# Second layer of a two-layer graph network: s1 rows copied earlier, first six steps in halves, last two steps by row tiles, last norm in three groups

**Profile.** How to read it: one execution, slowest core, us unless ns; L and a number is a source line. 1 busy time by engine, 2 the same in 40 slices (tenths; PEclk the granted TensorE clock), 3 DMA queues, 4 the chain that set the end, 5 groups by cost and what they waited for, 6 DMA issues and landing times.

```text
span 474.2 us, 12537 instructions; the slowest of 8 cores (472.0 to 474.2 us)
## 1 busy us (share of the span) xinstructions
PE 436.3 (92%) x5323; PEld 321.6 (68%) x5339; DVE 400.1 (84%) x692; ACT 314.8 (66%) x391; POOL 348.4 (73%) x291
## 2 busy tenths in 40 slices
PE   6998999999999989999988999988977989999994
PEld 3564767777776766786766776757843877787883
DVE  2455889999998989899999899999988899998734
ACT  2336768886755958766949655655677687868671
POOL 1333778899798799889899788987764565656791
PEclk9899999999999999999999999999998999999999
DMA  7898500743001020401310101001010000000022
GB/s 159 182 148 141 84 2 1 118 63 47 1 3 46 1 46 3 100 14 46 46 26 1 46 3 46 1 1 47 1 46 2 1 0 1 2 1 0 1 87 92
DMA packets 17255, 19.67 MB, mean 41 GB/s; under 512 B 1328, under 2 KB 15664, under 8 KB 17200
## 3 DMA queue, kind: packets, MB, share of 16 engines
q0 software_dynamic: 7488, 8.39, 12.4%
q1 hardware_dynamic: 9168, 9.97, 7.3%
q10 hardware_dynamic: 544, 0.52, 0.4%
HBM read 23.07 MB, written 2.10 MB: 53 GB/s over the span
## 4 chain that ended last, share of the span: by engine, by line
PE 56%; DVE 22%; POOL 8%; ACT 7%; issue 5%; POOLq 0%; DVEq 0%; ACTq 0%
PE R L1451 9%; PE S L1420 9%; DVE probs L951 9%; PE S L1372 5%; POOL prest L538 5%; PE S L1577 5%; PE S L1578 5%; PE S L1579 5%; PE R L1372 5%; PE R L1447 3%; ACT probs L704 3%; PE R L1448 2%; PE R L1449 2%; PE R L1556 2%; DVE st L990 2%
## 5 line engine op out<-in xcount | busy, mean ns | idle before, releaser
L538 POOL TENSOR_TENSOR prest<-probs 128x1024 f16<-128x1024 f32 x96 | 182.8, 1918 | 40.2 <-ACT probs L704 39.9
L704 ACT ACTIVATE probs<-probs,lift 128x1024 f32<-128x1024 f32 x128 | 145.5, 1148 | 80.1 <-DVE probs L951 79.7
L951 DVE SCALAR_TENSOR_TENSOR probs<-S,limit 128x1024 f32<-128x1024 f32 x128 | 151.3, 1215 | 2.1 <-PE S L1420 1.8
L1420 PE MATMUL S<-Q,K 64*128 64x512 f16 x768 | 96.3, 378 | 10.1 <-DVE probs L951 8.8
L1447 PE MATMUL R<-V,probs 128*128 128x65 f16 x768 | 100.7, 194 | 3.7 <-DVE osb L978 1.6
L1447 PEld LDWEIGHTS R<-V,probs 128*128 128x128 bf16 x768 | 83.6, 113 | 29.6 <-issue 18.5
L1448 PE MATMUL R<-V,probs 128*128 128x64 f16 x768 | 100.6, 194 | 0.0
L1449 PE MATMUL R<-V,prest 128*128 128x65 f16 x768 | 99.4, 192 | 0.0
L1451 PE MATMUL R<-V,probs 128*128 128x65 f32 x512 | 89.7, 288 | 0.0
L1451 PEld LDWEIGHTS R<-V,probs 128*128 128x128 f32 x512 | 76.7, 190 | 0.0
L1449 PEld LDWEIGHTS R<-V,prest 128*128 128x128 f16 x768 | 72.4, 99 | 0.0
(11 more groups left out here) (202 smaller groups left out, 798.0 us busy)
## 6 DMA issues: line engine op xcount, KB each, us to landing
limit<-adj POOLq DMA_DIRECT2D x12, 512.0 KB, 11.1
xin<-x SPq DMA_DIRECT2D x4, 512.0 KB, 4.0
Q<-x1t SPq DMA_DIRECT2D x4, 512.0 KB, 2.9
probs<-x SPq DMA_DIRECT2D x2, 512.0 KB, 11.0
Q<-adj POOLq DMA_DIRECT2D x4, 256.0 KB, 4.6
out<-xTh SPq DMA_DIRECT2D x2, 512.0 KB, 3.1
xin<-x SPq DMA_DIRECT2D x2, 256.0 KB, 4.5
x1t<-x SPq DMA_DIRECT2D x1, 512.0 KB, 9.8
```

What stands on the lines that cost most here:

```text
L538: pool.tensor_tensor(prest[:, t % SLOTS, :, :], probs[:, t % SLOTS, :, :], pbf[:, t % SLOTS, :, :], ALU.subtract).then_inc(pool_rest_made, 1)
L704: act.activation(probs[:, t % SLOTS, :, :], probs[:, t % SLOTS, :, :], ACT.Exp, scale=1.0 / SC, bias=lift[:, 0:1]).then_inc(exped, 1)
L951: dve.scalar_tensor_tensor(probs[:, t % SLOTS, :, :], S[:, t % 2, :, :], -CLIP, limit[:, tile(t), blk(n)].unsqueeze(1).to_broadcast([P, 2, ...
L1420: last = pe.matmul(S[:, t % 2, e, :], lhsT=K[rows_e, kk, o, m * P:(m + 1) * P], rhs=Q[rows_e, n, qk * FT + o, :], start=(kk, qk) == passes ...
```

**Old kernel.**

| what | value |
|---|---|
| time, median of 3 | 478.64 us |
| profiled execution: its time / span of its slowest core | 475.98 us / 474.2 us |
| busy: PE, DVE, POOL, ACT | 436.3, 400.1, 348.4, 314.8 us |
| first sum of the second layer on PE (L1577) | starts at 363.81 us |
| PE busy and granted clock, 356 to 364 us | 4.92 of 8.00 us, 0.94 |
| 364 to 368 us | 4.00 of 4.00 us, 0.69 |
| 368 to 377 us | 8.89 of 9.00 us, 1.00 |
| 377 to 441 us | 61.31 of 64.00 us, 1.00 |
| 441 to 467 us | 25.89 of 26.00 us, 1.00 |
| DVE busy, 420 to 430 / 440 to 450 / 450 to 460 us | 9.75 / 8.24 / 4.48 us of 10 |

**Task.**

```python
# layer 0: attention of 4 heads in chunks of 256 keys, projection, two layer norms -> x1 (called x below)
x = _layernorm(x + _L0_gnn_ref(x, adj, ...), axis=-1)

# layer 1
h = jnp.einsum('bnf,fo->bno', x, W)
s1 = jnp.einsum('bno,o->bn', h, a1)
s2 = jnp.einsum('bno,o->bn', h, a2)
e = jax.nn.leaky_relu(s1[:, :, None] + s2[:, None, :], negative_slope=0.2)
e = e + (1.0 - mask) * -1000000000.0
attention = jax.nn.softmax(e, axis=-1)
out = jnp.einsum('bnm,bmo->bno', attention, h)
x = _layernorm(x + out, axis=-1)
```

**Modification.** The rows s1 of the blocks 0 and 1 are copied behind the last x1 transposes, those of the blocks 2 and 3 among the first `leaky` calls, all ahead of the first exponential; four of eight filler matmuls go. The first six steps take exponential, remainder and sums by halves. `shifts_due` hands the shifts out in another rhythm, and `RUNS` begins with 0, 3, 3, 4, 3, 3 in place of 2, 3, 3, 3, 3, 2. The last two steps are summed tile by tile, both steps of a tile before the next tile. The last norm goes in the groups (0, 1), (2), (3): tiles 0 and 1 on ScalarE, tiles 2 and 3 on VectorE as (r - mean) * rstd with no shift, and tiles 2 and 3 are stored one by one.

```diff
...
@@ -241,7 +243,7 @@
         LOGITS = 3
         UNITS = NB * CH * KT
-        RUNS = ((2, 3, 3, 3, 3, 2, 1, 3), (2, 2, 1, 2, 3, 2, 1, 3), (2, 2, 1, 2, 3, 2, 0, 0), (0,) * CH)
+        RUNS = ((0, 3, 3, 4, 3, 3, 1, 3), (2, 2, 1, 2, 3, 2, 1, 3), (2, 2, 1, 2, 3, 2, 0, 0), (0,) * CH)
         RUN_AT = {}
         left = [(n, m) for n in range(1, NB) for m in range(MT)]
         for k in range(NB * CH):
@@ -270,7 +272,14 @@
         def shifts_due(v):
-            return min(UNITS, v + 6 + min(v // 8, 2))
+            return min(UNITS, v + LOGITS + min(v // 4, 3) + min(max(v - 12, 0) // 8, 2))
+
+        HALVED = 6
+        LAST = (slice(0, 2), slice(2, 3), slice(3, 4))
+
+        def parts_done(k, part=KT - 1):
+
+            return KT * k + part + 1 if k < HALVED else HALVED + k + 1
         def blk(n):
@@ -286,9 +295,14 @@
         def g_rest(eng, k, done):
-            eng.wait_ge(g_exped, k + 1)
             if k >= GR:
                 wait_used(eng, k - GR)
+            if k < HALVED:
+                for i in range(KT):
+                    eng.wait_ge(g_exped, parts_done(k, i))
+                    eng.tensor_tensor(prest[:, k % GR, i, :], gprobs[k % GP][:, i, :], g_hi(k)[:, i, :], ALU.subtract).then_inc(done, 1)
+                return
+            eng.wait_ge(g_exped, parts_done(k))
             eng.tensor_tensor(prest[:, k % GR, :, :], gprobs[k % GP], g_hi(k), ALU.subtract).then_inc(done, 1)
         def g_hi(k):
@@ -329,7 +343,7 @@
         def s1_bank(n):
-            return (O[:, 1, :], Sf[:, 1, :], Sf[:, 2, :], Sf[:, 0, :])[n]
+            return (O[:, 1, :], Sf[:, 2, :], Sf[:, 1, :], Sf[:, 2, :])[n]
         def mix_tile(n, h):
@@ -440,14 +454,14 @@
                 for n in range(0, NB - 1):
                     store(n)
-                sp.wait_ge(ln_done[2], 1)
+                sp.wait_ge(last_pair, 1)
                 sp.dma_start(out_v[NB - 1, :, half(0)], x1t[:, half(0), :]).then_inc(stored, 16)
-                for done in last_two:
+                for t, done in zip((2, 3), last_two):
                     sp.wait_ge(done, 1)
-                sp.dma_start(out_v[NB - 1, :, half(1)], x1t[:, half(1), :]).then_inc(stored, 16)
+                    sp.dma_start(out_v[NB - 1, :, t], x1t[:, t, :]).then_inc(stored, 16)
             batch()
-            sp.wait_ge(stored, (NB + 1) * 16 + AHEAD)
+            sp.wait_ge(stored, (NB + 2) * 16 + AHEAD)
         @block.gpsimd
         def _(pool):
@@ -658,8 +672,11 @@
                     rstd_late(LATE_RSTD.index(j))
                 for g, t in LATE_POOL.get(j, ()) if n == NB - 1 else ():
                     normalise_late(g, t)
-            for h in range(2):
-                rstd_half(2, 0, h)
+            for g, tiles in enumerate(LAST):
+                pool.wait_ge(last_mean, g + 1)
+                pool.tensor_scalar(rs[:, 0, tiles], mv[:, tiles, 1], EPS, None, ALU.add).then_inc(last_eps, 1)
+                pool.wait_ge(last_eps, g + 1)
+                pool.tensor_tensor(rs[:, 1, tiles], rs[:, 0, tiles], mhalf[:, tiles], ALU.pow).then_inc(last_rstd, 1)
         @block.scalar
         def _(act):
@@ -813,6 +830,13 @@
                 last = n == NB - 1
                 for j in range(CH):
                     k = n * CH + j
+                    if k < HALVED:
+                        for i in range(KT):
+                            act.wait_ge(g_added, 2 * k + i + 1)
+                            act.activation(gprobs[k % GP][:, i, :], gprobs[k % GP][:, i, :], ACT.Exp, scale=1.0 / GS,
+                                           bias=g_lift[:, 0:1]).then_inc(g_exped, 1)
+                            leaky(2 * k + i + LOGITS)
+                        continue
                     if 2 * k + 3 < UNITS:
                         leaky(2 * k + 3)
                     if not last and j == MAX_AT:
@@ -860,25 +884,28 @@
             read_columns(2)
             for m in range(2 * NT, 3 * NT):
                 read_rows(m)
-            read_s1row(0)
             for h in range(2):
                 normalise(1, NB - 1, h, x1t)
             for h in range(2):
                 x1T_value(NB - 1, h)
+            read_s1row(0)
+            read_s1row(1)
             read_columns(3)
             read_rows(3 * NT)
             read_columns(4)
             for m in range(3 * NT + 1, MT):
                 read_rows(m)
-            for u in (1, 2, 0):
-                leaky(u)
-            for n in range(1, NB):
-                read_s1row(n)
+            leaky(1)
+            leaky(2)
+            read_s1row(NB - 2)
+            leaky(0)
+            read_s1row(NB - 1)
             for n in range(NB):
                 gat(n)
-            normalise(2, 0, 0, x1t)
-            act.wait_ge(ln_shift[2], 2)
-            act.activation(x1t[:, 2, :], r1[:, 2, :], ACT.Identity, scale=rs[:, 1, 2:3], bias=nmr[:, 2:3]).then_inc(last_two[0], 1)
+            act.wait_ge(last_shift, 1)
+            for t in range(2):
+                last = act.activation(x1t[:, t, :], r1[:, t, :], ACT.Identity, scale=rs[:, 1, t:t + 1], bias=nmr[:, t:t + 1])
+            last.then_inc(last_pair, 1)
         @block.vector
         def _(dve):
@@ -1181,27 +1208,32 @@
             def finish_last():
                 n = NB - 1
-                for t in range(NT + 1):
-                    if t < NT:
-                        dve.wait_ge(acc_done, n * NT + t + 1 + AHEAD)
-                        dve.reciprocal(lrz[:, t:t + 1], g_acc(t)[:, 0:1]).then_inc(lrz_made, 1)
-                    if t > 0:
-                        dve.wait_ge(acc_read, n * NT + t + AHEAD)
-                        stats(2, t - 1)
+                for t in range(NT):
+                    dve.wait_ge(acc_done, n * NT + t + 1 + AHEAD)
+                    dve.reciprocal(lrz[:, t:t + 1], g_acc(t)[:, 0:1]).then_inc(lrz_made, 1)
+                    dve.wait_ge(lrz_made, n * NT + t + 1)
+                    dve.scalar_tensor_tensor(r1[:, t, :], g_acc(t)[:, 1:F + 1], lrz[:, t:t + 1], x1s[:, n, t, :],
+                                             ALU.mult, ALU.add).then_inc(acc_read, 1)
+                    dve.wait_ge(acc_read, n * NT + t + 1 + AHEAD)
+                    if t == 0:
+                        dve.wait_ge(late_mean, NB - 1)
+                    dve.bn_stats(st[:, t, :], r1[:, t, :]).then_inc(last_stats, 1)
+                    if t == 0:
+                        continue
+                    g = t - 1
+                    dve.wait_ge(last_stats, t + 1)
+                    for i in range(NT)[LAST[g]]:
+                        last = dve.bn_aggr(mv[:, i, :], st[:, i, :])
+                    last.then_inc(last_mean, 1)
                     if t == 2:
-                        mean_half(2, 0, 0)
-                    if t < NT:
-                        dve.wait_ge(lrz_made, n * NT + t + 1)
-                        dve.scalar_tensor_tensor(r1[:, t, :], g_acc(t)[:, 1:F + 1], lrz[:, t:t + 1], x1s[:, n, t, :],
-                                                 ALU.mult, ALU.add).then_inc(acc_read, 1)
-                mean_half(2, 0, 1)
-                for h in range(2):
-                    shifts_half(2, 0, h)
-
-            def normalise_last():
-
-                dve.wait_ge(ln_shift[2], 2)
-                dve.tensor_scalar(x1t[:, 3, :], r1[:, 3, :], rs[:, 1, 3:4], nmr[:, 3:4], ALU.mult, ALU.add).then_inc(last_two[1], 1)
+                        dve.wait_ge(last_rstd, 1)
+                        for i in range(2):
+                            last = dve.tensor_scalar(nmr[:, i:i + 1], mv[:, i, 0:1], rs[:, 1, i:i + 1], -1.0, ALU.mult, ALU.mult)
+                        last.then_inc(last_shift, 1)
+                for t, done in zip((2, 3), last_two):
+                    dve.wait_ge(last_rstd, t)
+                    dve.tensor_scalar(x1t[:, t, :], r1[:, t, :], mv[:, t, 0:1], rs[:, 1, t:t + 1],
+                                      ALU.subtract, ALU.mult).then_inc(done, 1)
             def stats_late(g):
@@ -1328,7 +1360,6 @@
             for n in range(NB):
                 gat(n)
             finish_last()
-            normalise_last()
         @block.tensor
         def _(pe):
@@ -1556,32 +1587,54 @@
                 pe.matmul(logit(u), lhsT=onesb, rhs=mdiag[:, n % 2, :, :].rearrange("p t c -> p (t c)"),
                           start=False, stop=True, skip_group_check=True).then_inc(g_shift, 1)
+            def gat_part(k, q, i):
+
+                j = k % CH
+                acc = Sf[:, q, :]
+                cols = slice(q * P, (q + 1) * P)
+                m = j * KT + i
+                first, end = j == 0 and i == 0, j == CH - 1 and i == KT - 1
+                hi, lo = g_hi(k)[:, i, cols], prest[:, k % GR, i, cols]
+                pe.matmul(acc[:, 0:F + 1], lhsT=hi, rhs=Vg[:, m, 0, 0:F + 1], start=first, stop=False)
+                pe.matmul(acc[:, 1:F + 1], lhsT=hi, rhs=Vg[:, m, 1, 1:F + 1], start=False, stop=False)
+                return pe.matmul(acc[:, 0:F + 1], lhsT=lo, rhs=Vg[:, m, 0, 0:F + 1], start=False, stop=end)
+
```

(76 more changed lines are left out.)

**Predicted.** TensorE was taken to set the second layer's pace wherever kept fed, leaving gains only before the first sum, in stalls and after the last. Sum: 2.2 - 0.6 + 0.7 + 1.4 - 0.3 = 3.4 us, so 475.3 us; range 473.0 to 477.4.

**Effect.** Change in run time: +0.34%.

| | before | after |
|---|---|---|
| median, 20 runs each | 478.65 us | 481.01 us |
| ratio after / before, 95% interval | | 1.0034 (1.002 to 1.0047) |

What follows compares the result with a forecast made beforehand.

Steps and rivals of the forecast that it cites:

- later stalls, around 381 us: Second layer, behind the transposes: TensorE's stalls around 381 us shrink by about 0.7 us.
- the strongest way to the slower side: Second layer: new stall holds clock low a whole step (3 us), maxima delayed, last remainder late: 480 us; chance of slower 0.06.
- 2.2 us at the transposes: Ahead of TensorE's fifth step: finished running maximum transposed near 375 us instead of 377.22, 2.2 us gained.
- The forecast of the first sum: Start of the second layer: copies moved and halved exponential and remainder let the first sum start near 358.9, 5 us earlier.
- The forecast that TensorE would then stand before its fifth step: Second layer: TensorE, done with four steps near 371.5, stands about 3.5 us for VectorE's finished maximum.
- the maximum was to be ready 1.3 us earlier: VectorE, same work, loses some 1.3 us of its own waits, so the maximum is ready near 375.0.
- the front's terms of the sum: Second layer's front: 2.2 us gained at the transposes, 0.6 lost to the clock, 0.7 gained in later stalls.
- The 0.6 us for a clock lowered by the new stall: Stall before TensorE's fifth step may lower the clock again, costing about 1 us; entered in the sum as 0.6 lost.
- The end: Last norm and row tiles: shift dropped (0.34), VectorE's 0.41 for ScalarE's 0.60, no VectorE backlog (about 0.8): 1.4 us less.
- The 0.3 us for a wait on the last remainder: Last two steps: they need the last remainder earlier, giving 0.3 us back.

**Why the prediction was wrong.**

**The cause of the slowdown.** TensorE subtracts the row maximum from the logits of each half step with one matmul, called the shift, and does these shifts some halves ahead of its sums. The change hands them out 9 halves ahead from the 28th half on, where 8 were handed out before. That line alone, put into the kernel before, cost 2.9 us (ratio 1.006, 1.0038 to 1.0082); set back to 8 in the changed kernel it turned the ratio of 1.0034 into 0.9954. The shift that needs a leaky value made behind VectorE's divisions then stands one half step behind a block's start, and all sums behind it wait: 3.7 us of waits for ScalarE between 400 and 450 us on core 6 of after, 0.9 before, 1.0 with the lead set back. Before, the same shift stood two half steps behind the start. No sum started between 445.50 and 447.30 us while the shift waited. The page Perfetto Trace Analysis of the Trainium skill says, in its section "Tensor Engine Instruction (MATMUL, LD_WEIGHTS)", that TensorE's execution queue reorders only in a limited way, by pulling weight loads ahead of matmuls under way. The trace agrees: the sums stayed behind the shift, and the first of them followed it at 447.30.

**Where the time went on all cores.** The profiled executions reach the second layer at different times, so the stretches are counted from a matmul ahead of every changed line (the first `R<-W1h` matmul behind 325 us, at 339.53 us on core 6 before). "Transposes" are those of the finished running maximum of block 1. Each number is the median of the eight cores in us, of cores 4 to 7 for the changed kernel, where the others were late.

| kernel | to the first sum | to the transposes | transposes to last reciprocal | last reciprocal to end |
|---|---|---|---|---|
| before | 24.28 | 37.66 | 90.57 | 6.48 |
| changed | 19.72 | 37.47 | 93.23 | 5.00 |
| changed, lead 8 | 19.72 | 37.57 | 89.82 | 5.02 |
| changed, lead 8, seven running maxima of block 1 on 8 columns only | 19.72 | 34.96 | 89.82 | 5.00 |
| changed, all steps whole, hand-out as before | 22.25 | 36.61 | 90.40 | 4.98 |
| before, with the new end alone | 24.27 | 37.67 | 90.19 | 4.97 |
| before, with lead 9 alone | 24.28 | 37.84 | 93.99 | 6.58 |

The changed kernel wins 0.2 us up to the transposes and 1.5 behind the last reciprocal, and loses 2.7 between them: 1.0 us slower in all, where the ratio of the slowest cores says 1.6 (0.0034 of 478.65).

**The step that failed.** The prediction's sum had no term for the hand-out of the shifts; it said only that later stalls, around 381 us, "shrink by about 0.7". Those did shrink: on core 6 TensorE was busy 8.00 of the 8 us from 377 to 385, against 6.80 before. The stalls further on, of which the sum knew nothing, grew from 0.9 to 3.7 us. The new formula stood in the diff, and the two had to be compared for one and the same half, also for the late blocks, where the diff seemed to speak of the first steps only. As the strongest way to the slower side it named a low clock, delayed maxima and late remainders; none of them makes the 2.7 us behind the transposes, which the one line of the lead makes alone.

**The second step that failed: 2.2 us at the transposes.** The forecast of the first sum, 5 us earlier, was right to half a microsecond: 24.28 against 19.72 us, 4.6 earlier. The forecast that TensorE would then stand before its fifth step for VectorE's maximum was right too: it waited 1.70 us for it, with 3.11 us idle from 368 to 377 us. But the maximum was to be ready 1.3 us earlier because VectorE would lose waits of its own, and the transposes 2.2 us earlier. On core 6 the transposes went from 377.22 to 375.77 us, but 1.14 us of these 1.45 were there before the changed code began. Counted from the common matmul, the maximum's last part started 0.53 us later than before on this core, and the transposes of the median core came 0.2 us earlier. With all steps whole the first sum was 2.5 us later than with halves and the transposes were 1.0 us earlier, so the halves move the first sum and hold back the maximum that caps it. With part of the maximum's work left out, the transposes came 2.6 us earlier and the kernel took 472.25 us in place of 474.46.

**With the lead repaired, the front is still short of the forecast.** The changed kernel with a lead of 8 has the ratio 0.9954, and the new end alone has 0.9959: on the slowest core the copies, the halves and the new spread of the maxima together add nothing that these runs can tell, where the front's terms of the sum (2.2 - 0.6 + 0.7) had 2.3 us. Copies and end with all steps whole have 0.9929, so the copies may be worth some tenths of a per cent; that is not settled.

**The clock: no cost behind the stall, and an open question ahead of it.** The 0.6 us for a clock lowered by the new stall did not come: after the idle of 3.11 us the granted clock was 1.00 from 377 to 385 us. It was at the lower level, 1.2 GHz, before that, at the first sums: 0.79 granted from 356 to 364 us, with matmuls of 257 columns 0.2 us apart up to 360.67 us and 0.11 apart from 361.09. Before the change it was at the lower level there too. On the cores 0, 2 and 3 of the changed kernel the clock was low already from 340 us on, and they reached the transposes at 380.8 to 381.5 us, 5 to 6 us behind cores 4 to 7; behind the transposes they took the same 93.2 us. What the change has to do with that is not shown, nor how much of the measured 481.01 us it makes.

**The end: right.** Forecast 1.4 us; from the last reciprocal to the end core 6 took 4.99 us in place of 6.41, 1.42 less. The end put alone into the kernel before brought 2.1 us (ratio 0.9959). The 0.3 us for a wait on the last remainder did not show: with the new end alone the stretch from the transposes to the last reciprocal was 0.4 us shorter than before.

So one line that came along with the front cost more than the end gave, and the front gave next to nothing.

**What to carry to other kernels.**

Where one engine does its work in the order of the program and hands out work ahead of itself, compare the lead of the old and the new formula at every block boundary, not only where the change aims: a longer lead is a wait as soon as what it asks for lies behind a block's closing work on another engine. Bringing a stage's start forward pays only up to the next thing that an engine without slack must finish; look for that instruction first, and shorten it if you want the start to count. Before you compare times of two profiles, take a point ahead of the change and see how far apart they are there: here 1.14 us of the 1.45 that looked like a gain lay ahead of it. Test parts alone: here the end was worth 2.1 us and one integer elsewhere hid it.

**What the runs showed that was not expected.**

The lead's cost was larger than the waits that the profile names: 3.41 us from the last running maximum of block 1 to the last reciprocal on core 6, with 2.7 us less in the list of waits. A part of that is how the list counts: it begins a wait at the modelled end of the matmul before (445.50 + 0.27 us), while sums that do not wait start 0.11 us apart, so each wait stands some 0.16 us too short.

A stall of TensorE need not lower its clock: 1.70 us of waiting ahead of the transposes, among 3.11 us idle in a stretch of 9, left the granted clock at 1.00, while the start of the layer ran at 0.79 in after and 0.94 and 0.69 in the two stretches from 356 to 368 us before. That low clock at the start seems to have its price although TensorE waits later on. In the changed kernel with eight fillers, cores 0 and 2 kept 1.00 from 356 to 364 us and reached the transposes 36.78 us after the common matmul; the other six, at 0.79, took 37.98 to 38.34. No experiment changed the clock alone.

The slowest core of after varied more from run to run (477.96 to 481.63 us, three runs above 500 us left out) than that of before (477.29 to 479.4 us, two slower runs left out). It was each time a core with a granted clock of 0.979 to 0.987; what lowers it on some cores and not on others is open.
